# Cross-attention and FFN on 8 cores: GpSimd makes the lower parts of the output weights, groups 5 and 6 in three passes

### What is the reference?

```python
def xattn(query, ctx, mask, wq, wk, wv, wo):   # query = layernorm(x)
    q, k, v = heads(query @ wq, 32), heads(ctx @ wk, 8), heads(ctx @ wv, 8)
    q, k = rope(q), rope(k)
    scores = einsum('bhgqd,bhkd->bhgqk', q.reshape(bs, 8, 4, s, 128), k) / sqrt(128)
    w = softmax(where(mask, scores, -1e9))
    return einsum('bhgqk,bhkd->bhgqd', w, v) @ wo

def ffn(x, gate_q, gate_s, up_q, up_s, down_q, down_s):
    Wg, Wu, Wd = dequant(gate), dequant(up), dequant(down)  # q[o, i] * s[o, i // 128]
    return (silu(x @ Wg.T) * (x @ Wu.T)) @ Wd.T

x = x + tanh(g_xattn[0]) * xattn(layernorm(x), ctx, ctx, mask, wq, wk, wv, wo)
x = x + tanh(g_ffn[0]) * ffn(layernorm(x), ...)
```

### What was edited?

The context goes out on ScalarE's queue; GpSimd instead of VectorE makes the lower parts, between its gate and up loads; groups 5 and 6 join the three-pass form, group 6's upper and lower products standing apart; the sums of block n are inverted ahead of its rotation; groups 6 and 7 use the last turned and attended banks; the mask, the scale steps, some down loads and the split of the scales move; the warm-up grows from 52 to 64 products.

```diff
--- before.py
+++ after.py
@@ -53,13 +53,13 @@
 WO_PIECES = REP * D // PIECE
 HK = KT // 2
 QKV_SLOTS, WO_SLOTS = 9, 8
-IN_PARTS = range(1, 5)
+IN_PARTS = range(1, 7)
 V_BUFFERS = 4
 AHEAD = 3
 LO_ROW = 32
 LAG = 3
-DOWN_BEHIND = ((), (0,), (1,), (2,), (), (3,), (4, 5, 6), ())
-WARM_UP = 52
+DOWN_BEHIND = ((), (0,), (1,), (2,), (), (3, 4), (5, 6), ())
+WARM_UP = 64
 KEEP_CLOCK, KEEP_CLOCK_EARLY = 32, 8
 EPS = 1e-5
 STATISTICS, NORM = 2, 6
@@ -178,7 +178,7 @@
 
         def turned_bank(g):
 
-            return ps_pT if g < KV - 1 else ps_last_pT
+            return ps_pT if g < KV - 2 else ps_last_pT
 
         def attended_bank(g):
 
@@ -216,15 +216,12 @@
                 sp.dma_start(down_w[:, 2 * j:2 * j + 2, :].bitcast(I32).rearrange("p t o -> p (t o)"), down_d[:, j, :]).then_inc(down_in[j], 16)
 
             sp.dma_start(x[:], x_d).then_inc(x_in, 16)
-            sp.dma_start(cT[:].rearrange("p k t -> p (k t)"), ctx_d).then_inc(ctx_in, 16)
-            load_qkv(0, KEYS_VALUES)
-            load_qkv(0, QUERIES[0])
+            for piece in range(QKV_PIECES):
+                load_qkv(0, piece)
             sp.dma_start(rope[:].rearrange("p a h -> p (a h)"), rope_d).then_inc(rope_in, 16)
-            load_qkv(0, QUERIES[1])
-            load_qkv(1, KEYS_VALUES)
+            for piece in range(QKV_PIECES):
+                load_qkv(1, piece)
             sp.dma_start(mask[:], mask_d).then_inc(mask_in, 16)
-            for piece in QUERIES:
-                load_qkv(1, piece)
             for piece in range(QKV_PIECES):
                 load_qkv(2, piece)
             for g in range(KV):
@@ -245,6 +242,7 @@
 
         @block.scalar
         def _(act):
+            act.dma_start(cT[:].rearrange("p k t -> p (k t)"), ctx_d).then_inc(ctx_in, 16)
             act.dma_start(ident[:], ident_d).then_inc(ident_in, 16)
 
             def standard_deviation(steps):
@@ -323,9 +321,9 @@
                 nc.scalar.activation(gains[:], gains[:], ACT.Tanh).then_inc(gains_done, 1)
 
             copy_values(0)
+            load_down_scales()
             copy_values(1)
             exponentials(0)
-            load_down_scales()
             copy_values(2)
             normalise_probs(0)
             copy_values(3)
@@ -348,7 +346,11 @@
                 exponentials(n - 1)
                 copy_probs(n - 2)
                 normalise_probs(n - 1)
+                if n == KV - 1:
+                    output_weights_hi(n - 1, [0])
                 copy_attended(n - 2)
+                if n == KV - 1:
+                    output_weights_hi(n - 1, [1])
                 if n == 5:
                     gate_factors()
             copy_probs(KV - 2)
@@ -471,14 +473,6 @@
                 dve.wait_ge(rotated, 3 * (g + 1))
                 nc.vector.tensor_tensor(qkT[:, g % 2, :], qkT[:, g % 2, :], rope_b[:], ALU.add).then_inc(roped, 1)
 
-            def output_weights_lo(g, pieces=range(WO_PIECES)):
-                for piece in pieces:
-                    i = g * WO_PIECES + piece
-
-                    dve.wait_ge(wo_hi_done, parts_of(g, piece))
-                    nc.vector.tensor_tensor(wo_lo[:, g % 2, piece, :], wo_w[:, i % WO_SLOTS, :], wo_hi[:, g % 2, piece, :].bitcast(F32),
-                                            ALU.subtract).then_inc(wo_lo_done, 1)
-
             def attended_lo(g):
                 dve.wait_ge(oT_done, g + 1)
                 nc.vector.tensor_tensor(oT_lo[:, g % 2, :], attended_bank(g), oT_hi[:, g % 2, :].bitcast(F32), ALU.subtract).then_inc(oT_lo_done, 1)
@@ -505,6 +499,8 @@
             dve.wait_ge(mask_in, 16)
             nc.vector.tensor_scalar(allowed[:], mask[:], 0.0, None, ALU.not_equal).then_inc(allow_done, 1)
             for n in range(1, 4):
+                if n == 2:
+                    split_scales()
                 if n >= 2:
                     invert_sums(n - 2)
                 rotate(n)
@@ -513,23 +509,22 @@
             invert_sums(2)
             for n in range(4, KV):
                 attended_lo(n - 3)
-                output_weights_lo(n - 3)
                 mask_scores(n - 1)
                 row_maximum(n - 1)
-                if n == 4:
-                    split_scales()
-                else:
+                if n > 4:
+                    scale_down(2 * n - 10)
+                invert_sums(n - 1)
+                rotate(n)
+                if n > 4:
                     scale_down(2 * n - 9)
-                rotate(n)
-                invert_sums(n - 1)
-                scale_down(2 * n - 8)
 
             mask_scores(KV - 1)
             row_maximum(KV - 1)
-            scale_down(FT - 7)
+            attended_lo(KV - 3)
             invert_sums(KV - 1)
             last_probs()
-            for t in range(FT - 6, FT - 3):
+            attended_lo(KV - 2)
+            for t in range(FT - 8, FT - 4):
                 scale_down(t)
 
             dve.wait_ge(y_done, KV - 1)
@@ -540,6 +535,8 @@
                 dve.wait_ge(last_y_done, half + 1)
                 ordered(lambda: nc.vector.scalar_tensor_tensor(x[:, cols], ps_last_y[half], gains[:, 0:1], x[:, cols], ALU.mult, ALU.add))
                 ordered(lambda: nc.vector.bn_stats(stats[:, half, :], x[:, cols]))
+                if half == 0:
+                    scale_down(FT - 4)
             row_statistics(1, 2)
             normalise(x1_normed, 2)
             scale_down(FT - 3)
@@ -607,11 +604,12 @@
             nc.gpsimd.memset(eps[:], EPS).then_inc(eps_set, 1)
             nc.gpsimd.memset(scores[:], MASKED).then_inc(filled, 1)
 
-            last_wo_in = (wo_in[(KV * WO_PIECES - 1) % WO_SLOTS], 16 * (KV * WO_PIECES // WO_SLOTS))
-            for j, (done, passed) in enumerate(((kv_done, 6), (kv_done, 8), (q_done, 8)) + (last_wo_in,) * (PAIRS - 3)):
-
-                pool.wait_ge(done, passed)
-                load_gate_up(j)
+            def output_weights_lo(g):
+                for piece in range(WO_PIECES):
+                    i = g * WO_PIECES + piece
+                    pool.wait_ge(wo_hi_done, parts_of(g, piece))
+                    nc.gpsimd.tensor_tensor(wo_lo[:, g % 2, piece, :], wo_w[:, i % WO_SLOTS, :], wo_hi[:, g % 2, piece, :].bitcast(F32),
+                                            ALU.subtract).then_inc(wo_lo_done, 1)
 
             def sum_groups(j):
 
@@ -622,6 +620,18 @@
                 nc.gpsimd.tensor_tensor(gate_up[:, j % 2, :, :, :], partial[:, j % 2, :, :, 0, :], partial[:, j % 2, :, :, 1, :],
                                         ALU.add).then_inc(gu_summed, 1)
 
+            for g in range(1, 4):
+                output_weights_lo(g)
+            pool.wait_ge(kv_done, 6)
+            load_gate_up(0)
+            output_weights_lo(4)
+            output_weights_lo(5)
+            pool.wait_ge(wo_in[(KV * WO_PIECES - 1) % WO_SLOTS], 16 * (KV * WO_PIECES // WO_SLOTS))
+            for j in range(1, 3):
+                load_gate_up(j)
+            output_weights_lo(6)
+            for j in range(3, PAIRS):
+                load_gate_up(j)
             for j in range(PAIRS - 1):
                 sum_groups(j)
 
@@ -687,7 +697,7 @@
             def turn_probs(g):
 
                 pe.wait_ge(probs_done, g + 1)
-                if 1 <= g < KV - 1:
+                if 1 <= g < KV - 2:
 
                     pe.wait_ge(*((oT_lo_done, g - IN_PARTS[0]) if g - 1 in IN_PARTS else (oT_done, g)))
                 for h in range(REP):
@@ -707,39 +717,41 @@
                     pe.wait_ge(down_scaled, t)
                 nc.tensor.matmul(scale_bank(t), row_of[:, t:t + 1].broadcast_to((P, P)), s_parts[:], start=True, stop=True).then_inc(scale_spread, 1)
 
-            def output_in_parts(g):
+            def output_upper_parts(g):
+
+                pe.wait_ge(oT_done, g + 1)
+                for h in ALL_HEADS:
+                    pe.wait_ge(wo_lo_done, parts_of(g, h // HK))
+                    for w in (wo_hi, wo_lo):
+                        nc.tensor.matmul(ps_y, oT_hi[:, g % 2, h * DH:(h + 1) * DH], output_of(w, g, h), start=False, stop=False)
+
+            def output_lower_parts(g):
 
                 pe.wait_ge(oT_lo_done, g - IN_PARTS[0] + 1)
                 for h in ALL_HEADS:
-                    pe.wait_ge(wo_lo_done, parts_of(g, h // HK))
-                    cols = slice(h * DH, (h + 1) * DH)
-                    hi, lo = oT_hi[:, g % 2, cols], oT_lo[:, g % 2, cols]
-                    passes = ((hi, output_of(wo_hi, g, h)), (hi, output_of(wo_lo, g, h)), (lo, output_of(wo_hi, g, h)))
-                    for i, (lhsT, rhs) in enumerate(passes):
-                        last = nc.tensor.matmul(ps_y, lhsT, rhs, start=False, stop=False)
+                    last = nc.tensor.matmul(ps_y, oT_lo[:, g % 2, h * DH:(h + 1) * DH], output_of(wo_hi, g, h), start=False, stop=(g == KV - 2 and h == REP - 1))
                 last.then_inc(y_done, 1)
 
-            def output_product(g, heads=ALL_HEADS):
-                pe.wait_ge(oT_done, g + 1)
-                for h in heads:
```

(42 more changed lines are left out.)

### Where does the old version spend its time?

The page is one execution under the profiler, slowest core; times in us unless marked ns, Lnnn a source line. Parts: engine busy times, 40 slices in busy tenths (PEclk is TensorE's granted clock), DMA queues, the critical chain, the costliest instruction groups (busy, mean ns, idle before and its releaser), DMA issues.

```text
span 132.5 us, 2569 instructions; the slowest of 8 cores (131.4 to 132.5 us)
## 1 busy us (share of the span) xinstructions
PE 124.4 (94%) x972; PEld 102.8 (78%) x972; DVE 89.4 (67%) x180; ACT 65.2 (49%) x201; POOL 12.7 (10%) x19
## 2 busy tenths in 40 slices
PE   6689979999899999999999999899999999999992
PEld 6679779999657997997998898655478898766460
DVE  3500635858580899699699699662166999986932
ACT  4060000083929961925836606563143699987500
POOL 3000000000000000200000001060000034455000
PEclk9999999999999999999999999999999999999999
DMA  4899999999999999999999999999999300000002
GB/s 88 220 291 306 344 338 313 342 349 313 344 339 323 347 252 306 281 313 210 328 361 329 347 320 242 235 227 268 182 173 167 56 2 0 5 2 0 5 0 79
DMA packets 9284, 29.64 MB, mean 224 GB/s; under 512 B 1436, under 2 KB 2076, under 8 KB 9272
## 3 DMA queue, kind: packets, MB, share of 16 engines
q1 hardware_dynamic: 7632, 25.63, 59.8%
q0 software_dynamic: 1008, 3.67, 16.8%
q10 hardware_dynamic: 632, 0.18, 0.7%
HBM read 32.88 MB, written 0.26 MB: 250 GB/s over the span
## 4 chain that ended last, share of the span: by engine, by line
PE 56%; DVE 19%; DMA 9%; ACT 7%; issue 3%; SPq 3%; POOL 1%; ACTq 0%; DVEq 0%
DMA qkv_w<-in_wqkv 9%; PE ps L828 8%; PE ps L665 8%; PE ps L728 8%; PE ps L719 6%; PE ps L817 4%; PE ps L699 4%; DVE rope_b L467 4%; PE ps L675 3%; PE ps L788 3%; DVE qkv_w L560 2%; ACT probs L310 2%; ACT probs L318 2%; PE ps L694 2%; PE ps L656 2%
## 5 line engine op out<-in xcount | busy, mean ns | idle before, releaser
L310 ACT ACTIVATE probs<-scores,neg_max 128x128 f32<-128x128 f32 x32 | 12.5, 390 | 22.6 <-DVE neg_max L497 22.6
L665 PE MATMUL ps<-xT,qkv_w 128*128 128x128 f32 x192 | 22.4, 275 | 0.0
L665 PEld LDWEIGHTS ps<-xT,qkv_w 128*128 128x128 f32 x192 | 21.9, 192 | 0.0
L467 DVE SCALAR_TENSOR_TENSOR rope_b<-ps,rope 64x640 f32<-64x640 f32 x16 | 13.1, 822 | 11.6 <-PE ps L675 11.1
L560 DVE SCALAR_TENSOR_TENSOR qkv_w<-ps,gate_up_s,qkv_w 128x128 f32<-128x128 f32 x56 | 15.5, 344 | 1.8 <-ACT qkv_w L377 1.7
L377 ACT ACTIVATE qkv_w<-ps,gate_up_s 128x128 f32<-128x128 f32 x56 | 15.0, 390 | 2.2 <-PE ps L817 2.2
L449 DVE TENSOR_TENSOR down_w<-ps,down_w 128x512 f32<-128x512 f32 x14 | 9.4, 680 | 6.1 <-PE ps L708 6.1
L318 ACT ACTIVATE probs<-probs,inv_sum 128x128 f32<-128x128 f32 x28 | 8.9, 390 | 9.3 <-DVE inv_sum L501 9.2
L817 PE MATMUL ps<-fT_hi,gate_up_w 128*128 128x128 f16 x112 | 12.9, 219 | 0.0
L817 PE MATMUL ps<-fT_lo,gate_up_w 128*128 128x128 f16 x112 | 12.9, 219 | 0.0
L604 POOL DMA_DIRECT2D gate_up_w<-in_gate_up_q x7 | 3.9, 562 | 83.6 <-PE ps L656 73.5
(11 more groups left out here) (76 smaller groups left out, 201.8 us busy)
## 6 DMA issues: line engine op xcount, KB each, us to landing
qkv_w<-in_wqkv SPq DMA_DIRECT2D x24, 512.0 KB, 15.8
wo_w<-in_wo SPq DMA_DIRECT2D x16, 512.0 KB, 18.8
down_w<-in_down_q SPq DMA_DIRECT2D x7, 512.0 KB, 22.1
gate_up_w<-in_gate_up_q POOLq DMA_DIRECT2D x7, 512.0 KB, 10.3
x<-in_x SPq DMA_DIRECT2D x1, 256.0 KB, 3.5
cT<-in_ctx_t SPq DMA_DIRECT2D x1, 256.0 KB, 4.3
y_out<-x SPq DMA_DIRECT2D x2, 128.0 KB, 1.7
rope<-in_rope SPq DMA_DIRECT2D x1, 128.0 KB, 8.0
```

The lines of the kernel that those rows point to most:

```text
L310: last = nc.scalar.activation(probs[:, g % 2, h, :], scores[:, g % 2, h, :], ACT.Exp, bias=neg_max[:, g % 2, h:h + 1], accum_out=row_sum[: ...
L467: nc.vector.scalar_tensor_tensor(turned[there], kq[here], QK_SCALE, rope[here, 1, :].unsqueeze(1).broadcast_to((HALF, REP + 1, S)), ALU.mu ...
L665: last = nc.tensor.matmul(ps_kq[g % 2][:, (h + 1) * S:(h + 2) * S], queries_of(g, h, kt), xT[:, kt, :], start=(kt == 0), stop=(kt == KT - 1))
```

### How fast was the old version?

| what | before |
|---|---|
| runs | 134.16 and 135.53 us, median 134.85 |
| profiled execution | 134.34 us, its span 132.5 us |
| spans of the cores | 131.4 to 132.5 us, granted clock 0.998 to 1.0 |
| busy in the span | PE 124.4 us, VectorE 89.4, ScalarE 65.2, GpSimd 12.7 |
| DMA | 29.64 MB; engines at nine tenths or more from about 6 to 99 us |

### What happened to the run time?

Change in run time: +1.5%.

The changed kernel took 136.64 us (median of 11 runs, 136.0 to 137.62), 1.0154 times the kernel before, with a 95% interval of 1.0095 to 1.0213: slower by about 1.5%, where 132.4 us was forecast. The ratio compares these 11, with a mean of 136.66 us, with the five executions of the kernel before (133.73 to 135.66 us, mean 134.59) that are left when those with one die at a lower clock or over 1.5% above the fastest are set aside. (In the change itself, only group 6's turned probabilities got a bank of their own; its attended values stayed where they were.)

The account below looks back on a forecast made before the run. TensorE was taken to bound the stretch from 17.5 to 96.97 us, idle only about 1.5 us. Savings of 1.4 (products), 0.5 (waits), 0.2 (scale product) and 0.3 (head) made 2.4 us: 134.85 - 2.4, about 132.4 us, range 131.0 to 135.0.

Parts of the forecast that it names:

- VectorE loses 9.4 us of subtractions, which were hardly on the path: Lower-part subtractions leaving VectorE for GpSimd: 9.4 us less VectorE work, given no term of its own in the gain.
- group 6 was tight on GpSimd: Group 6's subtractions follow two loads waiting for the last output weights; lower parts ready at about 90 us, when TensorE wants them.
- The strongest way to slower: GpSimd's 1,024-column subtractions take twice the estimate, slow VectorE too; group 6's upper products wait some 5 us: 138 us; slower 0.08.
- three passes for groups 5 and 6: Output products of groups 5 and 6 on TensorE, three-pass instead of 32-bit: 0.7 us saved a group, 1.4 us for both.
- the earlier inverted sums and the separate bank: Group 6's transposes: removes their 0.37 us wait for ScalarE's copy and about 0.1 us ahead of it, 0.5 us in the sum.
- a scale product: One 0.49 us scale product ahead of the last product moves between its halves, costing about 0.25 us there: net 0.2 us saved.
- The head: Kernel start, whose chain ends in a 12.55 us transfer: the mask's 64 KB now come after the queries, 0.3 us saved.
- the last output weights landed earlier: Landing at 87.1 us before, expected about 4 us earlier, since two slow GpSimd transfers no longer run before them.

### Why was the prediction wrong?

The forecast was 132.4 us in a range of 131.0 to 135.0; the kernel took 136.64 us, 1.0154 (1.0095 to 1.0213) of before.

The main cause is a conflict of two engines. GpSimd's two subtractions of 1,024 columns for group 6 ran at 86.2 to 90.9 us, and VectorE's product that normalises the last probabilities, begun at 87.35 us, did not finish before them: 4.05 us instead of 0.69. In all five profiles in which the two met, on all 40 cores, the product ended 0.54 to 0.57 us after the second subtraction, whenever it had begun (1.1 to 5.3 us long); with no subtraction beside it, it took 0.69 us on every core of five others. TensorE had nothing to do but wait for it, 3.2 us on the slowest core, and behind the wait its granted clock was 0.50, the 1.2 GHz level, until 95 us, so that eight products took 3.11 instead of 1.85 us. Among the cores of that one execution the time from the last score mask to the core's end grows by the wait, us for us (46.5 us with a wait of 0.9, 48.2 with 2.4), and by another 1.2 to 1.6 us where the clock fell. With the two subtractions put back on VectorE alone, the product took 0.69 us on all cores, the wait and the fall of the clock were gone, and the stretch from the last score mask to the update of x was 13.72 us, against 18.27 with the conflict. That was on another chip, where the 0.81 clock in mid-kernel had already drawn product and subtractions apart: with the subtractions left on GpSimd, but ahead of its two loads, the stretch was 13.7 us there too. On a third chip, where both ran, the core with a product of 2.2 us needed 47.1 us from mask to end, and the form with VectorE's subtractions 45.8 to 45.9. When ScalarE made the last probabilities instead, its four activations took 1.28 us also where they ran wholly beside GpSimd's subtractions. With filler products in the wait the changed kernel went from 138.39 to 137.26 us (medians, on one chip), so some 1.1 us is the clock's part there.

Point by point:

- That failed: the step "VectorE loses 9.4 us of subtractions, which were hardly on the path". It counted what VectorE loses, and not which of its remaining instructions would stand beside a GpSimd subtraction. The forecast saw that group 6 was tight on GpSimd, and asked only whether the lower parts would come in time. They came at 90.85 us on core 0 for a foreseen 90, ahead of their use; what TensorE waited for was VectorE's own work. The Trainium skill (SBUF — State Buffer, Who interferes with whom) says that a VectorE instruction with two SBUF inputs contends with a GpSimd one that reads SBUF, and calls the port pair they share an exclusive lock. By that rule the traces agree: 4.05 and 1.12 us beside a subtraction, 0.69 without.
- The strongest way to slower, with 138 us, came near the outcome by a mechanism that was only half right. It had GpSimd's subtractions taking twice the estimate of 2.5 us, so that TensorE waits for the lower parts, and VectorE slowed in general. They took 2.37 us, TensorE waited for the probabilities, and VectorE's work on PSUM was not slowed at all.
- Not foreseen: the clock. In the first profile it fell on six of eight cores behind waits of 1.8 to 3.2 us and cost 1.2 to 1.6 us beyond the wait; it held on the two with 0.9 and 2.4 us, and on another chip also behind 3.5 and 3.8 us.
- Right, as the kernel without the conflict shows: three passes for groups 5 and 6, the earlier inverted sums and the separate bank bring time. Behind the last mask the forecast had 2.1 us (1.4 for the products, 0.5 for waits, 0.2 for a scale product), and 14.95 to 13.72 us is 1.2. By the pieces of the two chains the output products of groups 5 and 6 fell from 7.13 to 5.80 us, that is 1.3, and the wait with the transposes of group 6 by 0.56 us, for the 0.5 foreseen. What had the wrong sign is the scale products: five instead of four stand behind the mask now, 1.62 us instead of 1.19, and one of the four had filled the time of ScalarE's copy, in which TensorE now stands 0.36 us.
- The head: 0.3 us foreseen, nothing found. The mask of group 0's scores starts at 23.84 us before and 23.91 after (medians of the cores), and the next two are 0.05 to 0.07 us later too. The 0.3 us that the median core has gained at the last mask arose behind the head; one scale product fewer ahead of that mask is worth some 0.23 us of it, an estimate from its 0.23 us in the chain. That 0.3 us stand at that mask is luck.
- Right: the last output weights landed earlier by 2.4 to 5.5 us core by core, with a median of 4.
- Open: the size of the whole gain without the conflict. With group 6's lower parts on VectorE the kernel took 0.9941 of before (0.9914 to 0.9968), but on a chip that held TensorE's clock at 0.81 from 46 to 60 us on four cores, which by the mean clocks it rarely did with the kernel before; the changed kernel was not timed there. An estimate from rows of the first chip: the last core's mask at 85.4 us and 45.7 us behind it give a span of 131.1 us, 1.4 less than the 132.5 before, so about 1% and not the 2.4 us of the forecast.
- Open too: what the late lower parts would cost by themselves. An estimate from rows of core 0: with a product of 0.69 us TensorE's transposes could start at 88.23 us and the fifth upper product, which needs the second lower part, at about 90.0, so that it would wait some 0.9 us for 90.85. The same sum gives 0.3 us or less on the other cores.
- Open: why the changed work went with the clock of 0.81 on one chip and not on another.

### What carries over to other kernels?

Before moving elementwise work to GpSimd, list the VectorE instructions that will run beside it and read two SBUF operands (or cast in SBUF), and see which of them TensorE waits for; give those another engine, or the GpSimd work another time. A slow helper that is off the path can be on it through a neighbour of 0.69 us. Where a wait of TensorE can't be avoided, price the clock behind it as well, as a chance and not as certain. Count also what a step moves from one side of a measured stretch to the other before calling it a gain.

### What did the runs show of the hardware?

- Beside a GpSimd subtraction of two SBUF operands these VectorE instructions kept their time: the masked copy out of PSUM (0.74 us), the row maximum of one SBUF operand (0.69), the reciprocal (0.18), the rotations out of PSUM (0.82) and the subtraction of an SBUF from a PSUM operand (0.68). These did not: the product and the addition of two SBUF operands (0.69 to 5.30 us; 0.83 to 1.17) and casts from SBUF to SBUF (0.42 to 2.5). ScalarE's four activations on the probabilities kept their time too (1.28 us).
- On core 0 after, the product of 512 columns found no gap between two subtractions in a row: begun 1.2 us ahead of the first one's end, it still ended behind the second; so it was on six of the eight cores. The two casts of 14 partitions got through between two of them.
- The issue of four GpSimd loads did not hold back the same product in the kernel before: 0.69 us, on cores 2 and 6 wholly within their 2.11 us.
